# Second gelu evaluations on ScalarE and fp16 splits of three more gelu quarters in the last feed-forward blocks

### What is the reference?

```python
def _L0_ffn_ref(x, W1, b1, W2, b2):
    def _ternary(w):
        scale = jnp.maximum(jnp.mean(jnp.abs(w)), 1e-08)
        w_t = jnp.clip(jnp.round(w / scale), -1.0, 1.0)
        return w + jax.lax.stop_gradient(w_t - w)
    h = jnp.einsum('bsd,fd->bsf', x, _ternary(W1)) + b1
    h = jax.nn.gelu(h, approximate=False)
    out = jnp.einsum('bsf,df->bsd', h, _ternary(W2)) + b2
    return out
x = L0_attn_u                                             # (8, 1024, 128) float32
x = x + 0.5 * _L0_ffn_ref(_layernorm(x), W1, b1, W2, b2)  # W1 (512, 128), W2 (128, 512)
x = x + _L0_attn_ref(_layernorm(x), ...)
x = x + 0.5 * _L0_ffn_ref(_layernorm(x), W1, b1, W2, b2)
```

### What does the change do?

In blocks 5 and 6 ScalarE evaluates the gelus of quarters 1 and 3, and in block 7 that of quarter 2, a second time into the fp16 high part, behind the block's other gelus. This replaces VectorE's conversion of quarter 1 in blocks 5 and 6. Quarters (5, 3), (6, 3) and (7, 2) leave the fp32 down-products for two fp16 ones, and VectorE makes their low parts (`late_lo`). On TensorE the first pair of up-products of block 7 moves ahead of the down-products of (5, 3) and all of block 5's second tile. VectorE's residual add of block 4 moves ahead of the low parts of block 6; the add of block 5 now stands behind the low part of (6, 3), that of block 6 behind the one of (7, 2). GpSimd narrows four quarters of W2 instead of three.

```diff
@@ -77,7 +77,7 @@
         sm = sb("small_in", [P, SMALL_COLS])
         w1s, w2s = sb("w1_raw", [P, FF]), sb("w2_raw", [P, FF])
         size, sign = sb("size", [P, 2, FF]), sb("sign", [P, 2, FF])
-        w1, w2, w2_wide = sb("w1", [P, FF], F16), sb("w2", [P, NF - 1, D], F16), sb("w2_wide", [P, NF, D])
+        w1, w2, w2_wide = sb("w1", [P, FF], F16), sb("w2", [P, NF, D], F16), sb("w2_wide", [P, NF, D])
         b2_part, brow = sb("b2_part", [P, D], F16), sb("b2_rows", [P, D], F16)
         mixw = sb("mixw", [P, MIX_COLS])
         wprime, wk = sb("wprime", [P, 3 * D]), sb("wk", [P, K, 2 * D])
@@ -176,6 +176,7 @@
 
         (ffn1_stat, ffn1_rstd, ffn2_stat, ffn2_rstd) = (
             sem("ffn1_stat"), sem("ffn1_rstd"), sem("ffn2_stat"), sem("ffn2_rstd"))
+        hi_done, late_ready = sem("hi_done"), sem("late_ready")
         (ffn_normed, ffn_T, ffn_hi, ffn_lo, up_done, gelu_done, pool_split, third_ready, dve_split, down_done,
          resid_done) = (
             sem("ffn_normed"), sem("ffn_T"), sem("ffn_hi"), sem("ffn_lo"), sem("up_done"), sem("gelu_done"),
@@ -219,6 +220,10 @@
 
             return n <= NB or f >= NH or n == 2 * NB - 1 or f == 1
 
+        act_highs = ((5, 1), (5, 3), (6, 1), (6, 3), (7, 2),)
+
+        late_splits = ((5, 3), (6, 3), (7, 2),)
+
         def third_split(n):
 
             return NB <= n < 2 * NB - 1
@@ -393,6 +398,8 @@
                     pe.wait_ge(glu_done, NB * NG)
                 else:
                     pe.wait_ge(gelu_done, (n - 2) * NF + pair * 2 + 2)
+                if n == 2 * NB - 1:
+                    pe.wait_ge(hi_done, sum(h == n - 2 for h, _ in act_highs))
                 for f in (2 * pair, 2 * pair + 1):
                     o, cut = up_slot(n, f), slice(f * P, (f + 1) * P)
                     pe.matmul(o, w1[:, cut], xnT_hi[:, n % 2, :], start=True, stop=False)
@@ -426,6 +433,8 @@
                     pe.wait_ge(pool_split, n - NB + 1)
                 elif f == 1:
                     pe.wait_ge(dve_split, n - NB + 1)
+                elif (n, f) in late_splits:
+                    pe.wait_ge(late_ready, late_splits.index((n, f)) + 1)
                 else:
                     pe.wait_ge(third_ready, n - NB + 1)
                 o, cut = down_tile(n, t), slice(t * P, (t + 1) * P)
@@ -443,10 +452,12 @@
 
             def down2_wide(n, t):
                 down_bias(n, t)
-                down_wide(n, t, (3,) if third_split(n) else (2, 3))
+                whole = tuple(f for f in (2, 3) if not (third_split(n) and f == 2 or (n, f) in late_splits))
+                if whole:
+                    down_wide(n, t, whole)
 
             def down2_split(n, t, f):
-                last = f == (2 if third_split(n) else 1)
+                last = f == (3 if (n, 3) in late_splits else 2)
                 mm = down_split(n, t, f, last)
                 if last and (n == 2 * NB - 1 or t == T4 - 1):
                     mm.then_inc(down_done, 1)
@@ -730,26 +741,32 @@
             down2_split(5, 0, 0)
             down2_split(5, 0, 1)
             down2_split(5, 0, 2)
+            ffn_up(7, 0)
+            down2_split(5, 0, 3)
             down2_wide(5, 1)
             down2_split(5, 1, 0)
-            ffn_up(7, 0)
             down2_split(5, 1, 1)
             down2_split(5, 1, 2)
+            down2_split(5, 1, 3)
             ffn_up(7, 1)
             down2_wide(6, 0)
             down2_split(6, 0, 0)
             down2_split(6, 0, 1)
             down2_split(6, 0, 2)
+            down2_split(6, 0, 3)
             down2_wide(6, 1)
             down2_split(6, 1, 0)
             down2_split(6, 1, 1)
             down2_split(6, 1, 2)
+            down2_split(6, 1, 3)
             down2_wide(7, 0)
             down2_split(7, 0, 0)
             down2_split(7, 0, 1)
             down2_wide(7, 1)
+            down2_split(7, 0, 2)
             down2_split(7, 1, 0)
             down2_split(7, 1, 1)
+            down2_split(7, 1, 2)
 
         @block.scalar
         def _(act):
@@ -802,6 +819,10 @@
                     return
                 act.activation(h32[:, n % 2, f, :], ps, ACT.Gelu, bias=bias, scale=2.0)
                 act.activation(h_hi[:, n % 2, f, :], ps, ACT.Gelu, bias=bias, scale=2.0).then_inc(gelu_done, 1)
+
+            def gelu_hi(n, f):
+                act.activation(h_hi[:, n % 2, f, :], up_slot(n, f), ACT.Gelu, bias=b1[:, f:f + 1], scale=2.0)\
+                    .then_inc(hi_done, 1)
 
             def mix_split_hi(i):
                 act.wait_ge(mix_T, i + 1)
@@ -976,15 +997,20 @@
             ffn_gelu(5, 1)
             ffn_gelu(5, 2)
             ffn_gelu(5, 3)
+            gelu_hi(5, 1)
+            gelu_hi(5, 3)
             ffn_gelu(6, 0)
             ffn_gelu(6, 1)
             ffn_split_hi(7)
             ffn_gelu(6, 2)
             ffn_gelu(6, 3)
+            gelu_hi(6, 1)
+            gelu_hi(6, 3)
             ffn_gelu(7, 0)
             ffn_gelu(7, 1)
             ffn_gelu(7, 2)
             ffn_gelu(7, 3)
+            gelu_hi(7, 2)
 
         @block.vector
         def _(dve):
@@ -1042,9 +1068,17 @@
                 mark(dve.tensor_copy(h_hi[:, n % 2, 1, :], h32[:, n % 2, 1, :]), ("hidden", n))
 
             def hidden_lo(n):
-                settled(("hidden", n))
+                if (n, 1) in act_highs:
+                    dve.wait_ge(hi_done, act_highs.index((n, 1)) + 1)
+                else:
+                    settled(("hidden", n))
                 dve.tensor_tensor(h_lo[:, n % 2, 1, :], h32[:, n % 2, 1, :], h_hi[:, n % 2, 1, :], ALU.subtract)\
                     .then_inc(dve_split, 1)
+
+            def late_lo(n, f):
+                dve.wait_ge(hi_done, act_highs.index((n, f)) + 1)
+                dve.tensor_tensor(h_lo[:, n % 2, f, :], h32[:, n % 2, f, :], h_hi[:, n % 2, f, :], ALU.subtract)\
+                    .then_inc(late_ready, 1)
 
             def ffn_residual(n):
                 rows = flat(xres[:, span(n % NB), :])
@@ -1371,16 +1405,17 @@
             row_stats(FFN2, 3)
             aggregate(FFN2, 3)
             ffn_split_lo(6)
-            hidden_hi(5)
             ffn_norm(7)
             hidden_lo(5)
-            hidden_hi(6)
             ffn_split_lo(7)
+            late_lo(5, 3)
+            ffn_residual(4)
             hidden_lo(6)
-            ffn_residual(4)
+            late_lo(6, 3)
             ffn_residual(5)
             hidden_hi(7)
             hidden_lo(7)
+            late_lo(7, 2)
             ffn_residual(6)
             last_residual(0)
             last_residual(1)
@@ -1488,7 +1523,7 @@
 
             def narrow_w2():
                 pool.wait_ge(w2_wide_ready, 1)
-                pool.tensor_scalar(w2[:], w2_wide[:, 0:NF - 1, :], 1.0, 1.0, ALU.mult, ALU.mult).then_inc(w2_ready, 1)
+                pool.tensor_scalar(w2[:], w2_wide[:], 1.0, 1.0, ALU.mult, ALU.mult).then_inc(w2_ready, 1)
 
             def split_xvT_lo(i):
                 pool.wait_ge(xvT_split, i + 1)
```

### What does the profiler show before the change?

One profiled execution on the slowest core, in us unless ns is written; L12 is line 12 of the kernel. 1 busy time (PEld: TensorE's weight loads), 2 busy tenths in 40 slices (PEclk: granted clock), 3 DMA queues, 4 the chain that ended last, 5 costly groups with the idle time before them and its releaser, 6 DMA issues.

```text
span 74.8 us, 2153 instructions; the slowest of 8 cores (73.0 to 74.8 us)
## 1 busy us (share of the span) xinstructions
PE 69.3 (93%) x778; PEld 59.7 (80%) x778; DVE 59.5 (80%) x192; ACT 49.0 (65%) x130; POOL 41.7 (56%) x66
## 2 busy tenths in 40 slices
PE   2999899998899999999999998999999999989970
PEld 2516779796799989998998886989999997967960
DVE  4964897569998876787599899797999789798750
ACT  2969978999179369999960035685225896883800
POOL 5982915699939948997200043059333049698500
DMA  0359992003124725480000000000000000000422
GB/s 6 92 141 302 334 366 121 0 0 57 16 50 65 91 33 91 73 134 0 0 9 0 9 0 0 0 0 9 0 0 4 0 0 0 9 0 0 140 74 66
DMA packets 12678, 4.29 MB, mean 57 GB/s; under 512 B 10998, under 2 KB 11896, under 8 KB 12668
## 3 DMA queue, kind: packets, MB, share of 16 engines
q1 hardware_dynamic: 12660, 4.15, 22.3%
q10 hardware_dynamic: 8, 0.01, 0.2%
HBM read 3.07 MB, written 0.56 MB: 49 GB/s over the span
## 4 chain that ended last, share of the span: by engine, by line
PE 67%; DVE 16%; ACT 9%; issue 4%; POOL 1%; DVEq 0%; ACTq 0%
PE bank L363 7%; PE bank L420 7%; DVE xn L1021 5%; PE bank L595 4%; PE bank L609 4%; PE bank L597 4%; PE bank L596 4%; PE banks L531 3%; PE bank L464 3%; PE bank L469 3%; PE bank L463 3%; ACT h L801 3%; PE bank L358 3%; PE bank L368 3%; PE bank L519 3%
## 5 line engine op out<-in xcount | busy, mean ns | idle before, releaser
L1403 POOL TENSOR_TENSOR rstd<-mv,mhalf 128x2 f32<-128x2 f32 x12 | 8.6, 718 | 9.3 <-DVE mv L1015 9.1
L420 PE MATMUL bank<-w_wide,h 128*128 128x128 f32 x84 | 12.7, 286 | 0.0
L801 ACT ACTIVATE h<-banks,small_in 128x256 f32<-128x256 f32 x23 | 9.7, 473 | 2.9 <-PE banks L399 2.8
L420 PEld LDWEIGHTS bank<-w_wide,h 128*128 128x128 f32 x84 | 10.8, 192 | 0.2
L363 PE MATMUL bank<-ones_h 128*128 128x256 f16 x43 | 8.9, 363 | 1.3 <-DVE ones_h L1237 1.3
L1412 POOL TENSOR_TENSOR r_z<-z_ss,mhalf 128x2 f32<-128x2 f32 x4 | 2.8, 712 | 12.0 <-ACT sq L856 12.0
L363 PEld LDWEIGHTS bank<-ones_h 128*128 128x128 f16 x43 | 5.3, 130 | 4.3 <-issue 1.5
L1021 DVE TENSOR_SCALAR xn<-xres,mv,rstd 128x128 f32<-128x128 f32 x16 | 6.9, 470 | 1.1 <-POOL rstd L1403 0.9
L595 PE MATMUL bank<-zT_hi,l_hi 128*112 128x256 f16 x24 | 6.6, 276 | 0.0
L398 PE MATMUL banks<-xnT_hi,w 128*128 128x256 f16 x24 | 6.3, 290 | 0.3 <-DVE xnT_lo L1037 0.2
L597 PE MATMUL bank<-zT_hi,l_lo 128*112 128x256 f16 x24 | 6.5, 272 | 0.0
(11 more groups left out here) (168 smaller groups left out, 206.7 us busy)
## 6 DMA issues: line engine op xcount, KB each, us to landing
mlpw<-mlp_w SPq DMA_DIRECT2D x1, 592.0 KB, 8.3
mixw<-mix_w SPq DMA_DIRECT2D x1, 576.0 KB, 7.3
t_mat<-impulse_dram SPq DMA_DIRECT2D x4, 128.0 KB, 4.1
out<-xres SPq DMA_DIRECT2D x3, 128.0 KB, 2.2
xres<-x SPq DMA_DIRECT2D x2, 128.0 KB, 3.7
w_raw<-w1t SPq DMA_DIRECT2D x1, 256.0 KB, 5.3
w_raw<-w2t SPq DMA_DIRECT2D x1, 256.0 KB, 6.4
res_rows<-residue_rows SPq DMA_DIRECT2D x1, 256.0 KB, 6.5
```

What stands on the lines that cost most here:

```text
L420: mm = pe.matmul(o, h32[:, n % 2, f, cut], w2_wide[:, f, :], start=False, stop=last and f == fs[-1])
L801: act.activation(h32[:, n % 2, f, :], ps, ACT.Gelu, bias=bias, scale=2.0).then_inc(gelu_done, 1)
L1403: pool.tensor_tensor(rstd[:, which, span(i)], mv[:, which, span(i), 1], mhalf[:, span(i)], ALU.pow)\
```

### What were the times without the change?

| | |
|---|---|
| median of 3 runs | 76.69 us (76.35 to 77.28) |
| profiled execution | 76.57 us, span 74.8 us on the slowest core |
| spans of the 8 cores | 73.0 to 74.8 us, granted clock 1.00 on all |
| busy, share of the span | TensorE 93%, VectorE 80%, ScalarE 65%, GpSimd 56% |
| chain that ended last | TensorE 67%, VectorE 16%, ScalarE 9%, issue 4% |
| TensorE busy from 66.0 to 68.2 us | 1.75 of 2.20 us |
| TensorE busy from 68.2 to 70.2 us | 2.00 of 2.00 us |
| TensorE busy from 70.2 to 72.5 us | 2.24 of 2.30 us |

### What did the forecast say?

ScalarE's block 7 gelus were to bound the end: TensorE's 1.0 us saving goes into waits, ending near 72.3 us as before, plus perhaps 0.1 us for stores. Forecast 76.8 us, range 76.1 to 77.5 us.

### What happened to the run time?

New time over old: 1.0091, so slower.

The changed kernel takes 77.08 us (median of 15 runs, 76.78 to 77.92), the kernel before 76.49 us in the same comparison. The ratio is 1.0091 with a 95% interval of 1.0065 to 1.0117: 0.7 us slower by the ratio (0.6 us by the two medians), no change by the 2% bound, but clear of the noise.

A forecast was written before the change was run, and what follows sets the result against it.

The forecast's parts named there:

- TensorE would lose 1.0 us of work: Six fp32 tiles of 0.28 us become fp16 pairs of about 0.11 us; the 1.0 us goes into waits on ScalarE.
- ScalarE's extra pair in block 5: Two extra gelus take 0.78 us from a 0.43 us gap, so block 6 on ScalarE comes 0.35 us later.
- the gap of 0.43 us: ScalarE's gap in block 5, from which the pair of extra gelus was to take 0.78 us.
- 0.2 us had been forecast: Before block 7's up-products, the 0.68 us saved on VectorE's conversion become about 0.2 us.
- crowded stores: Block 6's residual moves from 71.0 to about 71.8 us; its store crowds the last ones, perhaps 0.1 us.
- The way to the other side: VectorE's 0.8 us subtractions delay block 5's end, then (7, 2)'s low part until 72.5 us: 78.3 us; slower, chance 0.05.

The follow-up runs named there:

- a second build of the change: The changed kernel whole, its two new semaphores replaced by counting on in two old ones, against the kernel before: ratio 1.0084 (1.0046 to 1.0121).

### Why the change moved the time by little, and what the forecast had right and wrong

**Main cause.** The change is 0.7 us slower (ratio 1.0091, 1.0065 to 1.0117) because what it adds behind the products costs more than the products save. The last feed-forward, from block 4's first gelu to the last residual, became 0.15 us faster (12.39 to 12.24 us). Against that stand 0.29 us outside the span (1.80 to 2.09 us) and 0.40 us in the tail behind the last residual (2.10 to 2.50 us). The sum is +0.54 us, at the lower end of the measured 0.5 to 0.9 us. The spans' mean start-up differs from one execution to the next by more than the 0.15 us that is left. Nearly all of each term comes with quarter (7, 2): with that one left in fp32 and the rest of the change in place, the stage took 12.47 us, 0.08 us longer than before, the tail 2.13 us, and the time outside the span was 1.87 us.

The forecast was 76.8 us, 0.1 us more than the 76.69 us known then, in a range of 76.1 to 77.5 us. The measured 77.08 us lies inside, but 0.29 us of it outside the span and 0.30 us of the tail were in no term of the sum; that they didn't carry the time out of the range is in part luck.

**That TensorE would lose 1.0 us of work and nearly all of it would turn into waits: right.** The forecast took 0.17 us less for each of six tiles. The fp32 products went from 12.7 to 10.5 us of busy time, all of TensorE's products, with the fp16 ones that replace them, from 69.3 to 68.6 us, and the last product of TensorE starts only 0.15 us earlier, counted from block 4's first gelu. The rest became waits: TensorE was through block 6 by 70.2 us of its trace and then stood before the fp32 product of (7, 3), which needs ScalarE's fourth gelu. That product started at 70.56 us, or 70.79 us by the clock of before. There the fp32 products of (7, 2) and (7, 3), which waited together for the same fourth gelu, had started at 70.73 us. ScalarE's four gelus of block 7 set this point in both kernels, and they start when block 5's down-products have freed their buffers, at 69.11 us before and 69.17 us after. (The row of before names the up-products as what ended this wait, but they were done at 68.80 us; block 5's last down-product ended at 69.02 us, and in the trace after at 68.86 us, 0.08 us before the gelu at 68.94 us.)

**That ScalarE's extra pair in block 5 would push everything of block 6 by 0.35 us: too much.** The forecast took 0.39 us for a gelu, the busy time of four, which holds the full length of the last one, divided by four. One behind the other they start every 0.36 us (two from 64.89 us on, the next at 65.61 us). So the pair costs 0.72 us and not 0.78 us. And the gap of 0.43 us was counted from the end of the gelu before it, while the next one could have started about 0.1 us before that end, as the starts 0.36 us apart and the 0.47 us of one gelu show; from there it was 0.54 us. Block 6 began 0.16 us later. So the up-products of block 7 began 0.33 us earlier (67.86 for 68.19 us by the same clock) where 0.2 us had been forecast, and block 5's down-products, the first gelu of block 7 and the end of TensorE each came 0.13 to 0.16 us earlier, against the kernel before, than forecast.

**That crowded stores would cost perhaps 0.1 us: the mechanism was right, the size not (0.40 us of tail).** Block 6's residual stands behind the low part of (7, 2), and the first tile's products of (7, 2) stand behind the second tile's fp32 product, so three residuals come within 1.1 us (1.7 us before) and each releases a store. Two stores that wait for SyncE take 0.42 and 0.45 us to issue instead of 0.33 us, and the last starts 0.15 us after its residual instead of 0.03 us. That makes 0.24 us. With the residual of block 6 alone held back, by a subtraction that nobody reads, TensorE's work untouched, the last issue slipped by as much and the tail grew from 2.10 to 2.32 us. With quarter (7, 2) left in fp32 the tail was 2.13 us again. The other 0.16 us of the tail lies between the last packet of data and the end of the span (0.88 us before, 1.04 us after, 1.03 us in a second build of the change, 0.7 to 1.3 us from core to core); the late store alone didn't bring it back (0.86 us), and what does is open. The Trainium skill, "DMA: Bandwidth & Descriptors", section "Anatomy of one DMA — SWDGE (gpsimd) path", says of DMAs that GpSimd issues that their fixed cost is mostly the wait for the memory to confirm the last bytes. The stores here are issued by SyncE; their trace shows the place, 0.88 us behind the last packet, and not what fills it.

**What the sum left out: time that no row of the span shows.** The time less the longest span was 1.80 us before (1.77 in the profiled execution) and 2.09 us after, in each of 15 runs between 2.03 and 2.15 us. The forecast had no term for it. Two more semaphores alone left it at 1.82 us, and the change without new semaphores had 2.08 us, so they are not it. Five activations of 128x1 on ScalarE and one copy of 128x1 on VectorE, put into the kernel before where the change has its own new instructions, raised it to 2.11 us with stage and tail unchanged. One more instruction on VectorE alone left it at 1.81 us, four more on ScalarE (the change without (7, 2)) gave 1.87 us. So what is shown is that six small instructions added at these places bring the 0.3 us, and that it doesn't grow in proportion: with 2153, 2154, 2157 and 2159 instructions in the profile it was 1.80, 1.81, 1.87 and 2.1 us. Whether it goes by ScalarE's program, by the total or by the place of the last ones, and why the last two cost so much, stays open. The Trainium skill, "Runtime: NRT & Kernel Launch", section "Instruction fetch mechanics", says that an engine's instructions are brought in by blocks of 256, and that the cost of crossing into the next block is mostly hidden. Such a crossing would be one candidate for a step, but the page of this profile has 6 and 4 packets of instructions both before and after, so no run here shows it.

**Why the wider conversion of W2 is not the cause.** Alone it gave a ratio of 0.9999 (0.9955 to 1.0043). It was not wholly hidden: on five of eight cores the mixer's products began 0.11 us later, with the whole change on three. On the slowest core of each of these two profiled executions they began when they had before.

**The way to the other side that the forecast named, 0.8 us subtractions on VectorE, came in part.** The low part of (6, 3), beside a subtraction on GpSimd, took 0.87 us where the one of (5, 3) took 0.41 us:

```profile
67.49 0.41 DVE L1080 TENSOR_TENSOR h_lo<-h,h_hi 128x256 f16<-128x256 f32 x1
68.61 0.87 DVE L1080 TENSOR_TENSOR h_lo<-h,h_hi 128x256 f16<-128x256 f32 x1
67.57 0.60 POOL L1540 TENSOR_SCALAR h_hi<-h 128x256 f16<-128x256 f32 x1 [0.15 <-ACT h L818]
68.25 0.94 POOL L1548 TENSOR_TENSOR h_lo<-h,h_hi 128x256 f16<-128x256 f32 x1
```

The Trainium skill, "GPSIMD Engine Reference", section "1. Specifications", says that GpSimd and a VectorE instruction with two SBUF inputs contend for the same interface. The trace agrees where both subtract (0.87 us); beside GpSimd's conversion VectorE kept its 0.41 us, and the conversion took 0.60 us instead of the 0.40 us of other blocks. But the low part of (7, 2) was ready at 71.34 us, and TensorE took it up at 71.45 us, behind other products, so it held nothing back.

### What carries over to other kernels?

Work taken off the busiest engine is worth only what the next wait leaves of it: here 1.0 us less of TensorE gave 0.15 us, because the gelus of the last block set its end before and after. Look at the stores behind the last results as a stage of their own: when the last three results came closer together, the last two 0.5 instead of 0.8 us apart, it cost 0.2 us though the last one was no later. And compare the time less the span of two kernels: a few more instructions, however small, can add 0.3 us that no row of the span shows, twice the 0.15 us that the change gained in its stage.

### What did the runs show of the hardware that was not expected?

- Five tiny activations and one tiny copy in idle time added 0.31 us outside the span (1.80 to 2.11 us); with four extra activations it was 0.07 us more than before, with one extra VectorE instruction 0.02 us.
- A store issued right behind another takes SyncE 0.42 to 0.45 us instead of 0.33 us.
- Two semaphores more cost nothing that can be measured (1.82 for 1.80 us outside the span).
- A conversion on GpSimd that became 0.11 us longer delayed the mixer by that on five of eight cores and not at all on the other three.
